# One transformer-like block on eight cores: TensorE's filler matmuls moved, a ScalarE copy cut in two, GpSimd additions and VectorE steps reordered

**Profiler page.** One profiled execution on the slowest core, in us unless ns is written; L12 is line 12 of the kernel. 1 busy time (PEld: TensorE's weight loads), 2 busy tenths in 40 slices (PEclk: granted clock), 3 DMA queues, 4 the chain that ended last, 5 costly groups with the idle time before them and its releaser, 6 DMA issues.

```text
span 193.1 us, 3231 instructions; the slowest of 8 cores (191.7 to 193.1 us)
## 1 busy us (share of the span) xinstructions
PE 156.3 (81%) x1027; PEld 122.7 (64%) x1027; DVE 151.6 (78%) x632; ACT 65.6 (34%) x180; POOL 27.2 (14%) x58
## 2 busy tenths in 40 slices
PE   7799999999899998681029963586889869999992
PEld 2557779998899974440003542242689759899992
DVE  0796588666689999898999998999988896447662
ACT  3269233333364431226000055000344532553330
POOL 4605840800300002110000100003000001100000
PEclk9999999999999999999556998599999996999999
DMA  4996000000000000000000000000000000000000
GB/s 95 306 354 239 3 2 0 3 2 0 0 3 2 0 3 0 3 0 0 0 0 2 0 3 0 0 0 0 0 5 2 0 0 5 0 27 3 2 0 27
DMA packets 2818, 5.27 MB, mean 27 GB/s; under 512 B 368, under 2 KB 1648, under 8 KB 2672
## 3 DMA queue, kind: packets, MB, share of 16 engines
q1 hardware_dynamic: 2800, 5.06, 8.5%
HBM read 4.80 MB, written 0.26 MB: 26 GB/s over the span
## 4 chain that ended last, share of the span: by engine, by line
DVE 44%; PE 43%; issue 6%; ACT 4%; POOL 2%; POOLq 0%; DVEq 0%; ACTq 0%
DVE seg_v L1212 11%; PE down_bank L428 10%; DVE warm_u L1202 7%; PE down_bank L319 6%; DVE hidden L1143 4%; DVE experts_f L1202 3%; PE up_b L307 3%; DVE rkv_u L1202 2%; PE up_a L307 2%; PE up_b L309 2%; PE up_b L308 2%; DVE experts_f L1238 2%; PE up_a L308 2%; PE up_a L309 2%; PE side L313 2%
## 5 line engine op out<-in xcount | busy, mean ns | idle before, releaser
L319 PE MATMUL down_bank<-warmer 128*128 128x512 bf16 x124 | 35.2, 430 | 13.9 <-DVE rkv_u L1202 12.6
L428 PE MATMUL down_bank<-down_w,hidden 128*128 128x128 f32 x256 | 34.9, 280 | 1.9 <-DVE acc L1158 1.1
L428 PEld LDWEIGHTS down_bank<-down_w,hidden 128*128 128x128 f32 x256 | 31.8, 194 | 3.2 <-issue 3.0
L319 PEld LDWEIGHTS down_bank<-warmer 128*128 128x128 bf16 x124 | 12.8, 108 | 29.7 <-DVE rkv_u L1202 13.0
L1212 DVE SCALAR_TENSOR_TENSOR seg_v<-warm_u 128x64 f32<-128x64 f32 (+2 forms) x106 | 20.9, 213 | 1.0
L692 ACT ACTIVATE silu<-up_a 128x256 f32<-128x256 f32 x32 | 12.3, 385 | 22.8 <-PE up_a L309 18.8
L307 PE MATMUL up_a<-x_hi,experts_lo 128*128 128x256 f32 x56 | 19.0, 340 | 0.8 <-DVE hidden L1143 0.8
L307 PE MATMUL up_b<-x_hi,experts_lo 128*128 128x256 f32 x64 | 19.0, 296 | 0.5 <-DVE hidden L1143 0.4
L309 PE MATMUL up_b<-x_lo,experts_hi 128*128 128x256 f32 x64 | 18.2, 285 | 0.0
L308 PE MATMUL up_b<-x_hi,experts_hi 128*128 128x256 f32 x64 | 18.2, 285 | 0.0
L1143 DVE TENSOR_TENSOR hidden<-silu,up_a 128x256 f32<-128x256 f32 x32 | 13.4, 418 | 5.6 <-ACT silu L692 5.5
(11 more groups left out here) (232 smaller groups left out, 295.9 us busy)
## 6 DMA issues: line engine op xcount, KB each, us to landing
experts_f<-in_experts SPq DMA_DIRECT2D x4, 512.0 KB, 8.3
down_w<-in_down SPq DMA_DIRECT2D x1, 1024.0 KB, 10.5
x_tok<-in_x SPq DMA_DIRECT2D x1, 256.0 KB, 3.8
attn_w<-in_attn_w SPq DMA_DIRECT2D x1, 256.0 KB, 5.2
rkvo_w<-in_rkvo SPq DMA_DIRECT2D x1, 256.0 KB, 10.2
lif_w<-in_lif_w SPq DMA_DIRECT2D x1, 256.0 KB, 10.6
lif_f<-in_lif_w SPq DMA_DIRECT2D x1, 256.0 KB, 11.3
out_x<-moe_out SPq DMA_DIRECT2D x2, 128.0 KB, 1.9
```

The lines of the kernel that those rows point to most:

```text
L319: mm(bank[:], warmer[:, 0:P], warmer[:], start=True, stop=True)
L428: last = mm(down_bank[:, at * C:(at + 1) * C], hidden[:, e % 2, c, j * P:(j + 1) * P], down_w[:, e, c], start=(c == 0), stop=(c == CHUNKS ...
```

**Starting point.**

| what | us |
|---|---|
| median of 3 runs | 195.2 (194.71 to 195.68) |
| the profiled execution: its time | 194.87 |
| its span on the slowest core | 193.1 |
| TensorE busy | 156.3 (81%) |
| VectorE busy | 151.6 (78%) |
| the chain that ended last | VectorE 44%, TensorE 43%, issue 6%, ScalarE 4% |
| one keep copy of `ffn_keep`, 128x1024 | 1.06 |
| an up matmul 128x256, mean over the program | 0.285 |

**Reference program.**

```python
x = x + attention(_layernorm(x))       # linear attention with a convolution, (8, 512, 128)
x = x + ffn(_layernorm(x))             # mixture of 8 experts, the best two weighted
x = x + srwkv_forward(_layernorm(x))   # spiking block
x = x + ffn(_layernorm(x))             # the same experts again

def lif_step(v, x_t):
    v = v + (x_t - v) * 0.5
    s = spike(v - 1.0)                 # 1 where v >= 1
    return v * (1.0 - s), s

def srwkv_forward(x, ...):
    # r, k, v: lif scans over the time of x@Wr, x@Wk, x@Wv;  h = 0.9*h + k*v;  y = r*h
    x1 = layernorm(x + y @ Wo)
    s1 = lif_scan(x1 @ W1 + b1)        # 512 features
    s2 = lif_scan(s1 @ W2 + b2)        # 128 features
    return layernorm(x1 + s2)
```

**Modification.** Seven places change. The first mismatch count no longer waits for half B's filled inputs. TensorE's warmers ahead of half B's count are released eight half steps sooner and are 18 instead of 14. Six warmers stand between half B's two counts inside the mixture A2. The keep copy of ScalarE is made in two parts of two chunks, and each scan waits for its own part. GpSimd adds the bias of the second layer norm behind each proof instead of ahead of it. `split_in(B1)` on VectorE stands three half experts later. Six half steps of half A's scan instead of nine stand ahead of `x1_stats(B)`.

```diff
@@ -486,7 +486,6 @@
                     pe.wait_ge(s.wrong_read, n)
                 else:
                     pe.wait_ge(s.sum_copied, 1)
-                    pe.wait_ge(of_half[B].rkv_filled, RKV)
                 for c in columns:
                     ins = mm(side2[0:1, 0:HN], ones_b[:], mismatch[:, c], start=(c == 0), stop=(last and c == columns[-1]))
                 if last:
@@ -588,6 +587,13 @@
                     pe.wait_ge(to.proved, BEHIND + 1)
                     g_tokens(h)
                 mm(side2[:, 0:1], warmer[:, 0:P], warmer[:, 0:1], start=True, stop=True).then_inc(to.g_ps, 1)
+
+            def counts_and_g(h):
+                count_ffn(h)
+                pe.wait_ge(of_half[h].d_filled, 1)
+                keep_warm(6, lif2_bank(h))
+                count_out(h)
+                g_tokens(h)
 
             attention()
             features(A1)
@@ -606,8 +612,8 @@
             block_out(A)
             keep_warm(10)
             ffn_in(A)
-            pe.wait_ge(of_half[B].chain, scan_steps(WARM_RKV, LONG))
-            keep_warm(14)
+            pe.wait_ge(of_half[B].chain, scan_steps(WARM_RKV, LONG) - 8)
+            keep_warm(18)
             count_rkv(B)
             keep_warm(3)
             block_out(B)
@@ -626,7 +632,7 @@
             keep_warm(3)
 
             mixture(A2, None, {(4, 1): lambda: ffn_out(B),
-                               5: lambda: (count_ffn(B), count_out(B), g_tokens(B)), (6, 0): lambda: g_proved(B),
+                               5: lambda: counts_and_g(B), (6, 0): lambda: g_proved(B),
                                7: lambda: features(B2)})
             down(A2, E - 1)
             add(A2, E - 2)
@@ -792,8 +798,9 @@
             def ffn_keep(h):
 
                 act.wait_ge(of_half[h].spiked, 1)
-                activation(f_keep[:, :, h * HN + 1:(h + 1) * HN + 1], f_spike[:, :, span(h)], ACT.Copy,
-                           scale=-HALF, bias=HALF).then_inc(of_half[h].kept, 1)
+                for k in range(0, FCH, 2):
+                    activation(f_keep[:, k:k + 2, h * HN + 1:(h + 1) * HN + 1], f_spike[:, k:k + 2, span(h)], ACT.Copy,
+                               scale=-HALF, bias=HALF).then_inc(of_half[h].kept, 1)
 
             def fill_out(h, done):
                 activation(d_in[:, 0, span(h)], lif2_bank(h)[:, 0:HN], ACT.Identity, scale=HALF, bias=half_b2[:, 0:1]).then_inc(done, 1)
@@ -967,12 +974,12 @@
                 last.then_inc(of_half[h].x2b_done, 1)
 
             rstd(ln_z, tiles_of(A), A)
-            x2_with_bias(A)
             rstd(ln_z, tiles_of(B), B)
             prove_in_front(A)
-            x2_with_bias(B)
+            x2_with_bias(A)
             rstd(ln_a, tiles_of(A), A)
             prove_in_front(B)
+            x2_with_bias(B)
             rstd(ln_a, tiles_of(B), B)
             prove_behind(A)
             rstd(ln_g, tiles_of(A), A)
@@ -1311,9 +1318,9 @@
 
                     dve.wait_ge(of_half[A].proved, ffn.check + 1)
                 meanwhile(2)
-                dve.wait_ge(of_half[h].kept, 1)
                 dve.wait_ge(of_half[h].f_filled, 2 * FCH)
                 for c in range(FCH):
+                    dve.wait_ge(of_half[h].kept, c // 2 + 1)
                     ins = st.did(scan(ffn, h, c))
                     meanwhile()
                 st.settle(ins)
@@ -1364,7 +1371,7 @@
             residual(B, side2)
             split_in(A1)
             lo_experts(GROUPS - 1)
-            mixture(A1, None, {0: lambda: norm_in(B1), 1: lambda: split_in(B1)})
+            mixture(A1, None, {0: lambda: norm_in(B1), (2, 1): lambda: split_in(B1)})
             rkv_a = rkv_segments(A, SHORT)
             mixture(B1, A1, {(0, 0): lambda: z_stats(A), (1, 0): lambda: z_norm(A),
                              **{e: lambda: go_on(rkv_a, 7) for e in range(1, E)}})
@@ -1384,7 +1391,7 @@
             go_on(rkv_b)
             running[:] = [ffn_a]
             rkv_check(B)
-            go_on(ffn_a, 9)
+            go_on(ffn_a, 6)
             x1_stats(B)
             go_on(ffn_a, 3)
             x1_norm(B)
```

**After the run.** Faster: a run takes 1.0% less time than it did.

The kernel after takes 193.62 us (193.20 to 193.80, 4 executions) against 195.44 us (194.71 to 196.38, 4 executions): a ratio of 0.9896, interval 0.9868 to 0.9924. The forecast was 193.1 us, between 191.8 and 194.6. The profiled execution took 193.51 us; its slowest core has a span of 191.7 us.

What follows compares the result with a forecast made beforehand. VectorE's chain of half steps and exact scans was to bound 75 to 158 us, TensorE's expert products the rest. Gains of 0.6 + 0.5 + 0.1 + 0.8 + 0.1 = 2.1 us gave 193.1 us, between 191.8 and 194.6.

Steps and rivals of the forecast that it cites:

- The keep copy: ScalarE's copy ahead of the exact scans: half the columns start half A's scan 0.5 us sooner; half B, partly hidden, 0.1.
- Half B's first proof: Count and proof up to 0.9 us sooner, three half steps moved behind the normalisation; 0.6 us lasts into the mixture.
- The six warmers: TensorE's 1.54 us gap at half B's last count: filling it keeps the clock, 0.8 us net on TensorE's chain.
- GpSimd's additions: GpSimd's bias additions, moved behind each proof: claimed to move nothing on the chain.
- The first count's wait: First mismatch count without its wait for half B's fill: 0.1 us, as the mismatch comes only just before the fill.
- The late split: VectorE's `split_in(B1)`, standing three half experts later: claimed to move nothing on the chain.

**Why the prediction was right in its total, and where its terms were wrong.**

**Main cause.** VectorE's chain through the spiking block (its half steps and exact scans, one behind the other) is 1.2 us shorter. Counted from the statistics that open the block, the last operation of the kernel ends at 115.77 us instead of 116.94 on the median core. ScalarE's keep copy cut in two, alone on the kernel before, moves that end by -0.76 us. The sooner warmers with six half steps for nine, alone, move it by -0.51 us on cores that keep their clock. GpSimd's moved additions cost 0.31: with them alone put back the end is 115.46. What is left between this and 116.94 - 0.76 - 0.51 is -0.21, for the first count without its wait, which wasn't run by itself. So the sum is -0.76 - 0.51 - 0.21 + 0.31 = -1.17.

**What the time adds to that.** The time is that of the slowest core. In the trace of before one core of eight lost its clock behind half B's last count (0.60 from 159 to 163 us, up matmuls of 0.41 us), and ended 1.2 us behind the others; after, none did. In the executions that have the spans of their cores on record, the median core's span is 192.2 us before (25 executions) and 191.1 after (4), and the slowest core's 193.0 and 191.8. The 1.8 us between the medians of 195.44 and 193.62 is more than these 1.1 to 1.2 us. The 25 later executions of the kernel before have a median of 194.75 us, so some 0.7 us of it lies in the four executions that stood for before. That the time came out so near to 193.1 is in part luck: the 0.7 us stood in for the 0.8 that TensorE's clock was to give back on every core. On VectorE's chain the forecast had 0.6 + 0.5 + 0.1 + 0.1 = 1.3 us, and the measured 1.17 is near it because the errors of the terms offset each other.

**The keep copy (forecast 0.5 for half A, 0.1 for half B): measured 0.36 and 0.38.** The exact scan was to start sooner, as it waits for half of the copy only, and half B's gain was to hide behind TensorE. The latter step failed: with the copy cut alone half B's gain comes through in full. Half A's was oversized because half the columns don't take half the time. One copy of 1,024 columns takes 1.06 us, the two of 512 take 1.15 us together, and in the chain of waits after, the first of them stands with 0.64 us. The Trainium skill, "VectorE: DVE Perf Modes", in its section on the TRN2 errata, says that operations of ScalarE and VectorE on operands in SBUF run slower than specified "by a fixed cost per instruction, not by a constant factor". These numbers agree.

**Half B's first proof (forecast 0.6): measured 0.5.** Warmers released eight half steps sooner were to let half B's first count and proof come up to 0.9 us sooner, and three half steps fewer ahead of half B's statistics were to make use of it. The count no longer waits for the warmers, but the proof won only some 0.5 us of the 0.9: from the end of the mismatch to the product that waits for the proof it was 2.61 us before (104.89 to 107.50) and is 2.11 after (105.74 to 107.85), as GpSimd also waits for the gated sum. This didn't matter. VectorE sets the time of the statistics by its own half steps, and with this change alone three fewer of them give 0.87 us there. Half A's spikes stay in place, as half steps of half B run in the shadow of half A's; half B's spikes come 0.73 us sooner. Of these 0.2 us are lost where half B's scan waits for its copy inside the mixture: it starts 2.08 us behind its spikes instead of 1.88.

**The six warmers (forecast 0.8): nothing on the usual core.** This is the step that failed most. The forecast saw TensorE pause for 1.54 us ahead of half B's last count and run slowly behind it, and took the low clock of the one profiled core for that of the kernel. With the six warmers alone the median core ends at 116.92 instead of 116.94, and after without them it ends at the same 115.77. They are worth about 1.2 us on a core that would have fallen, as such a core ended that much behind the others. On the kernel before, alone, they shorten the time by 0.4% (194.38 us, ratio 0.9961, interval 0.9929 to 0.9992). With the first proof's change alone and no warmers four cores of eight fell, and the time was that of before (ratio 0.9998). In the kernel after, where the keep copy shortens the gap to 1.34 us, no core of the trace fell even without them, and the time was 193.00 us. The Trainium skill, "TensorE: Matmul & The Clock Gate", in the part on the clock gate, puts it that "the default state is throttled, and activity releases the throttle". The traces agree so far: the clock fell behind a pause, and with TensorE busy again it came back (on the profiled core of before up matmuls took 0.41 us, and 0.28 again in the next expert). But it fell on one core of eight behind pauses of 1.53 to 1.55 us, and on four of eight behind pauses of 1.67 to 1.69, and two cores with 1.67 us went different ways. The length of the pause alone doesn't tell which core falls; what does stays open.

**GpSimd's additions (forecast: nothing on the chain): a loss of 0.3 us.** They were moved to a stretch in which VectorE never waits. Two half steps of 0.27 us beside them take 0.44 and 0.37 us, and with the additions back everything from half B's statistics to the end comes 0.3 us sooner. The Trainium skill, "SBUF — State Buffer", in "Who interferes with whom", says: "A DVE instruction with two SBUF inputs contends with a GpSimd instruction that reads SBUF". A half step has two such inputs, and the rows agree. The same additions slow half steps behind half A's proof too (0.35 us for one of 0.21), but before the change that stretch ended in a wait of 0.42 us, which hid it.

**The first count's wait (forecast 0.1): 0.2.** The count of half A's mismatches on TensorE, on the slowest core (the first line is of the kernel before, the second of the kernel after):

```profile
78.68 0.49 PE L491 MATMUL side<-mismatch,ones_b 128*1 128x256 bf16 x3 [0.84 <-ACT rkv_in L773]
79.49 0.49 PE L490 MATMUL side<-mismatch,ones_b 128*1 128x256 bf16 x3 [0.61 <-DVE mismatch L1276]
```

Before, it started 0.28 us behind the mismatch, held by ScalarE's fill for half B; after, 0.05 us behind it. Half A's statistics come 0.23 us sooner in each kernel that has the wait removed and at the same place as before in those that keep it. In the change as made, GpSimd's 0.3 us swallowed it.

**The late split** (VectorE's `split_in(B1)`, behind two more gated products, not three) was forecast to move nothing, and it doesn't: from the first normalised half of the first mixture to the statistics that open the spiking block it is 49.11 us before and 49.05 after.

**What to carry to other kernels.**

Where a time is that of the slowest of several cores, look at the clock of every core before costing a low one: what one core loses is no term of the usual core's sum, and it may still set the time. A change that shortens one engine's chain can widen another's gap and so give its gain back on some cores (here 1.54 us became 1.67, and four cores fell instead of one); time it together with what fills or closes the gap. Small work of GpSimd that reads SBUF is put where VectorE waits, not only where GpSimd itself has time.

**What the runs showed of the hardware that wasn't expected.**

- Two additions of 128x128 on GpSimd (0.87 us together) stretched two half steps of VectorE, 128x64 with two inputs in SBUF, from 0.27 to 0.44 and 0.37 us. They cost the kernel 0.31 us.
- In one execution a gap of 1.67 us left one core's granted clock at 1.00, and the same gap on another was followed by 0.57. A core that fell ended 1.1 to 1.2 us later than the median of those that didn't.
- An improvement of 0.5 us on the undisturbed cores (116.43 against 116.94) could be invisible in the time (ratio 0.9998), as four of eight cores lost their clock in its trace.
